# A selective-scan layer and a combining stage: later dt·u, gated transposes one step sooner, matmul operands filled to 128 rows, last columns copied in pairs, a residual sum moved in front

## The chip, the cores and the metric

The kernel runs on one core of one Trainium2 chip. The metric is the device time of one execution, in microseconds (us). The kernel before takes 9580.48 us, the median of three runs (9578.88 to 9583.94).

## What is computed

The input is `x` of shape (2, 64, 64, 256), in float32. Four layers follow one another: an attention over the 4096 positions of each image, a Fourier convolution, a selective scan (Mamba mixer) and a whitening. The change touches the third, and the stage that adds up its four results:

```python
# mixer: 8 sequences (2 images x 4 orders of reading) of 4096 positions
proj = x @ W_in.T; hs, gate = split(proj, 2)           # 512 channels each
hs = silu(causal_conv4(hs) + conv_b)                   # u
dt_r, Bm, Cm = split(hs @ W_x.T, [16, 32])             # 16 columns each
dt = softplus(dt_r @ W_dt.T + b_dt)                    # W_dt has 16 columns
state = exp(dt * A) * state + dt * B_t * u             # 16 states per channel, step by step
y = (state . C_t + hs * D) * silu(gate); return y @ W_out.T
# combining: h_i = x_i + mixer(rmsnorm(x_i)), o = sum of the 4 rmsnorm(h_i), flipped back, / 4
# then layernorm(o), then whitening over groups of 16 channels
```

## The kernel before

**Scan layer (`mamba`).** The 8 sequences are cut into 64 chunks of 512 positions (`NC` = 64, `T` = 512). A chunk takes 32 steps (`STEPS`); step k handles state k mod 16 of two of the four blocks of 128 channels. All five engines run the same loop over chunks and steps, each with its own work for step k, tied by semaphores. Each engine executes in the order written.

- VectorE (DVE): at 22 of the 32 steps ("owned") it multiplies dt·u by B (L1301, twice) and runs two scans (L1320). At the 10 steps of `POOLED` (2, 4, 7, 9, 12, 18, 20, 23, 25, 28) GpSimd has made the product, and DVE only scans (L1313, twice). `read_y` (L1328) multiplies the gate by the summed y ahead of steps 3 and 19.
- TensorE (PE): `spread` for step k+1 copies one row of B to all 128 partitions in PSUM (matmul of `pick_sb` and `parts`, bfloat16 in three parts, 48 rows, L1054). It can start when the scan of step k-1 has freed the buffer, and DVE needs it after the scan of step k. `add_y` for step k-3 transposes and adds `hc` (L1073). After these the PE does the piece of the next or the last chunk's other work that `PIECES` gives to this step: HS at 0 to 3, CONV at 4 to 11, gated transposes YT2 at 12 and 13, XP at 14 and 15, OUT at 16 to 18, DT at 19 to 22, YT0 (gated transposes, L1000) at 23 and 24, GATE at 25 to 28. Two PSUM banks take turns (`BANK`), so a piece waits until ScalarE has emptied the piece before the last one. The DT pieces multiply 16 rows (`rest[BCR:BCR+RK]`, `w_dt`) in float32.
- ScalarE (ACT): empties each piece one step later; `decay` and `decay_to_psum` make exp(dt·A) three steps and one step ahead (L1205, L1193); `carry_on` copies the last column of step k-1's two scan results into `carry` (L1211). DVE's scan of step K waits until the carry of step K-4 is taken, since `h` has four buffers. At the end of step 24 comes `softplus_ln` (L1186).
- GpSimd (POOL): `times_c` multiplies h by C (L1372, `hc`) at every step; `times_b` makes the product for a pooled step three steps ahead, after that step's `times_c` (L1363, `bu`). `dt_step` 0 at step 25 issues the DMA that adds two halves of dt (L1351); `dt_step` 1 to 4 at steps 27 to 30 wait for it and make du = dt·u of the next chunk (L1356).
- SyncE (SP) loads the rows of B and C, one issue for each, waiting for POOL to free the buffers.

```python
if k + BU_AHEAD in POOLED:                                  # POOL, step k, after times_c
    times_b(c, p, k + BU_AHEAD)
if k + BU_AHEAD - STEPS in POOLED and not last:             # k = 31: the product for step 2
    times_b(c + 1, 1 - p, k + BU_AHEAD - STEPS)
for i, at in enumerate(DT_STEPS): ...                       # then dt_step
```

**Combining (`combine_and_whiten`, first block).** 64 tiles of 128 positions. For tile n: SP loads five blocks; the PE flips three orders and adds the residual (`gather`, PSUM sets of three, done up to three tiles ahead); POOL adds the residual to the first order (`add_residual`, `co_h`, L1635); ACT squares and sums the four (`squares`, L1592) and takes the root (L1596); DVE takes reciprocals (L1525), sums four scaled orders into `acc` (L1533, L1536), and does the statistics and centring of earlier tiles; POOL makes `y` from `acc` (L1648) and, at the end, the shifted result of tile n-2 (L1643). POOL's turn n is: y(n), which waits for acc(n), then the residual sum of tile n+2, then the shift of tile n-2.

Of the kernel before, what the change touches and what calls it, by code (L numbers as in the profile page):

```python
# [1934 lines left out]
```

## Time and profile before

| | |
|---|---|
| median of three runs | 9580.48 us |
| the profiled execution: own time, span | 9573.12 us, 9571.1 us |
| granted TensorE clock, mean over the span | 0.902 of 2.4 GHz |
| busy: PE, DVE, ACT, POOL | 8598.3, 7460.1, 5642.2, 6861.0 us |
| first scan of the scan layer, end of its last | 2104.5, 9088.6 us from the start |
| chunks of the scan layer | 64 |
| combining: first and last y (L1648) | 9126.76, 9398.17 us |

Times in the trace are from the start of the span. The scan layer takes about 73% of it. Busy times of engines overlap; a matmul's shown length includes its pipeline, so that an engine can be shown busy while its next instruction has already begun.

### The profile page before, as it was taken

How to read it: one execution, taken by the hardware profiler on the slowest of the kernel's cores; microseconds unless marked ns; L12 is line 12 of the kernel's file. 1: busy time of each engine (PE TensorE's matmuls, PEld its weight loads, DVE VectorE, ACT ScalarE, POOL GpSimd, SP SyncE). 2: the span in 40 equal slices, each digit the busy share in tenths (PEclk: the TensorE clock that was granted, in tenths of full speed). 3: DMA queues.
4: the chain of work that ended last, by engine and by line, in shares of the span. 5: the costliest groups of instructions: out<-in, count | busy, mean ns of one | idle time of the engine just before them, and what ended most of it. 6: DMA issues, size and time to landing. Idle time of an engine off the chain costs nothing. (4 is left out here: it accounts for less than half of the span.)

```text
span 9571.1 us, 146569 instructions
## 1 busy us (share of the span) xinstructions
PE 8598.3 (90%) x39122; PEld 5471.8 (57%) x39122; DVE 7460.1 (78%) x8582; ACT 5642.2 (59%) x10464; POOL 6861.0 (72%) x3316
## 2 busy tenths in 40 slices
PE   8999998978989989899998898998989989899778
PEld 2774676645555555555555555555555555555557
DVE  7005201239999999999999999999999999999965
ACT  1222122346766777767777667776777776777653
POOL 0000000129999999999999999999999999999941
PEclk9999999988888898889888888888889888888899
DMA  0000001433444344434334443343433444344342
GB/s 25 13 13 27 9 13 32 138 107 117 123 122 123 120 121 124 122 121 123 121 121 123 123 121 120 122 123 121 123 120 121 123 122 123 120 120 124 111 150 67
DMA packets 610448, 984.76 MB, mean 103 GB/s; under 512 B 60275, under 2 KB 245591, under 8 KB 600423
## 3 DMA queue, kind: packets, MB, share of 16 engines
q1 hardware_dynamic: 600471, 908.49, 29.6%
q0 software_dynamic: 9216, 67.11, 3.8%
q8 instruction: 356, 5.83, 0.2%
q14 instruction: 405, 3.32, 0.1%
HBM read 811.79 MB, written 96.47 MB: 95 GB/s over the span
## 5 line engine op out<-in xcount | busy, mean ns | idle before, releaser
L1372 POOL TENSOR_TENSOR mm_hc<-mm_h,mm_c 128x1024 f32<-128x1024 f32 x2048 | 4819.2, 2379 | 222.7 <-DVE mm_h L1320 194.7
L1320 DVE TENSOR_TENSOR_SCAN mm_h<-mm_da,mm_carry,mm_p_q 128x512 f32<-128x512 f32 x2816 | 3443.0, 1264 | 0.0
L1073 PE MATMUL mm_p_y<-mm_ident,mm_hc 128*128 128x128 f32 x16384 | 2524.9, 304 | 5.3 <-POOL mm_hc L1372 5.3
L1073 PEld LDWEIGHTS mm_p_y<-mm_ident,mm_hc 128*128 128x128 f32 x16384 | 2066.9, 156 | 644.2 <-issue 559.6
L1301 DVE TENSOR_TENSOR mm_p_q<-mm_du,mm_p_q 128x512 f32<-128x512 f32 x2816 | 1791.4, 682 | 213.3 <-PE mm_p_q L1054 115.2
L1205 ACT ACTIVATE mm_da<-mm_dt,mm_a 128x512 f32<-128x512 f32 x2816 | 1872.0, 714 | 30.4 <-DMA mm_dt<-mm_sp_e 20.2
L1313 DVE TENSOR_TENSOR_SCAN mm_h<-mm_p_q,mm_carry,mm_bu 128x512 f32<-128x512 f32 x1280 | 1561.9, 1262 | 164.3 <-POOL mm_bu L1363 103.6
L1363 POOL TENSOR_TENSOR mm_bu<-mm_du,mm_b 128x1024 f32<-128x1024 f32 x640 | 1512.2, 2363 | 3.2 <-DMA mm_b<-bc 3.2
L1211 ACT ACTIVATE mm_carry<-mm_h,mm_keep_now 128x2 f32<-128x2 f32 x2047 | 597.3, 292 | 1219.2 <-DVE mm_h L1320 879.5
L1054 PE MATMUL mm_p_q<-mm_parts,mm_pick 48*128 48x512 bf16 x1408 | 593.6, 422 | 578.8 <-DVE mm_h L1320 411.4
L1193 ACT ACTIVATE mm_p_q<-mm_dt,mm_a 128x512 f32<-128x512 f32 x1280 | 857.2, 680 | 268.9 <-DVE mm_p_q L1301 268.5
L1054 PEld LDWEIGHTS mm_p_q<-mm_parts,mm_pick 48*128 48x128 bf16 x1408 | 131.9, 94 | 1513.4 <-DVE mm_h L1320 733.9
L1043 PE MATMUL mm_p_w<-mm_hs,mm_taps 128*128 128x512 f32 x2048 | 962.9, 593 | 0.0
L234 PE MATMUL at_p_all<-at_v,at_probs 128*128 128x257 f32 x4096 | 931.3, 381 | 11.9 <-DVEq L305 11.9
L354 POOL COPY at_qnow<-at_qa 128x512 bf16 x16 | 9.7, 609 | 1255.3 <-PE at_p_all L220 658.9
L297 DVE RECIPROCAL at_recip<-at_p_all 128x4 f32<-128x4 f32 x16 | 2.9, 182 | 1106.8 <-PE at_p_all L234 1106.8
L234 PEld LDWEIGHTS at_p_all<-at_v,at_probs 128*128 128x128 f32 x4096 | 778.4, 190 | 151.5 <-ACT at_probs L342 19.6
L342 ACT ACTIVATE at_probs<-at_p_all 128x1024 f32<-128x1024 f32 x256 | 260.4, 1023 | 865.2 <-PE at_p_all L220 865.2
L1043 PE MATMUL mm_p_w<-mm_xn,mm_w_in 128*128 128x512 f32 x1024 | 556.9, 672 | 26.8 <-DVE mm_carry L1286 26.7
L1043 PE MATMUL mm_p_w<-mm_w_in,mm_xn 128*128 128x512 f32 x1024 | 493.9, 606 | 59.0 <-ACT mm_yg L1148 58.8
L1043 PEld LDWEIGHTS mm_p_w<-mm_hs,mm_taps 128*128 128x128 f32 x2048 | 349.3, 190 | 249.3 <-issue 249.3
L1043 PE MATMUL mm_p_w<-mm_w_out,mm_yg 128*128 128x256 f32 x2016 | 474.1, 384 | 1.2 <-ACT mm_out L1163 1.2
(232 smaller groups left out, 9432.1 us busy)
## 6 DMA issues: line engine op xcount, KB each, us to landing
mm_c<-bc SPq DMA_DIRECT2D x2048, 256.0 KB, 3.2
mm_b<-bc SPq DMA_DIRECT2D x640, 256.0 KB, 3.5
mm_dt<-mm_sp_e POOLq DMA_DIRECT2D x64, 1024.0 KB, 7.8
xn<-fc_xn SPq DMA_DIRECT2D x256, 128.0 KB, 2.1
mm_xn<-xn SPq DMA_DIRECT2D x64, 512.0 KB, 4.4
mix<-mm_out SPq DMA_DIRECT2D x128, 256.0 KB, 3.6
co_xo<-mix SPq DMA_DIRECT2D x128, 256.0 KB, 2.8
at_xT<-in_xT SPq DMA_DIRECT2D x4, 2048.0 KB, 10.4
```

The costliest lines, as they stand in the source:

```text
L234: mm = nc.tensor.matmul(ps[:, 4 + g, 0:C + 1], probs[:, j % 2, r, g * P:(g + 1) * P], v_sb[:, jb, :], start=(jb == 0), stop=(jb == TILES - 1))
L1043: mm = nc.tensor.matmul(o, a, b, start=start, stop=stop)
L1054: nc.tensor.matmul(p_q[:, slot(p, k, "spread"), :], pick_sb[:, n, :], parts[:, p, :], start=True, stop=True).then_inc(s_bb, 1)
L1073: mm = nc.tensor.matmul(y_block(tb, j), hc[:, k % HB, j, tb * P:(tb + 1) * P], ident_sb[:, :], is_transpose=True, start=False, stop=(k % N ...
L1193: nc.scalar.activation(p_q[:, slot(p, k, j), :], dt[:, p, cb, :], ACT.Exp, scale=a_sb[:, cb * NS + k % NS:cb * NS + k % NS + 1]).then_inc( ...
L1205: nc.scalar.activation(da[:, k % 4, j, :], dt[:, p, cb, :], ACT.Exp, scale=a_sb[:, cb * NS + k % NS:cb * NS + k % NS + 1]).then_inc(s_da, 1)
L1211: nc.scalar.activation(carry[:, 1 - p, k, :], h[:, k % 4, :, T - 1], ACT.Copy, scale=keep_now[:, 1 - p:2 - p]).then_inc(s_carry, 1)
L1301: nc.vector.tensor_tensor(p_q[:, slot(p, k, j), :], du[:, p, 2 * q + j, :], p_q[:, slot(p, k, "spread"), :], ALU.mult).then_inc(s_bu, 1)
L1313: nc.vector.tensor_tensor_scan(h[:, k % 4, j, :], p_q[:, slot(p, k, j), :], bu[:, i % 2, j, :], carry[:, p, k, j:j + 1], ALU.mult, ALU.add ...
L1320: nc.vector.tensor_tensor_scan(h[:, k % 4, j, :], da[:, k % 4, j, :], p_q[:, slot(p, k, j), :], carry[:, p, k, j:j + 1], ALU.mult, ALU.add ...
L1363: nc.gpsimd.tensor_tensor(bu[:, i % 2, :, :], du[:, p, 2 * q:2 * q + 2, :], b_sb[:, i % BRING:i % BRING + 1, :].broadcast_to([P, 2, T]), A ...
L1372: nc.gpsimd.tensor_tensor(hc[:, k % HB, :, :], h[:, k % 4, :, :], c_sb[:, k % CRING:k % CRING + 1, :].broadcast_to([P, 2, T]), ALU.mult).t ...
```

## The change

1. The four dt·u steps of POOL go from steps 27 to 30 to steps 28 to 31; the DMA stays at step 25.
2. The gated transposes YT0 go from steps 23 and 24 to steps 22 (behind the last DT piece) and 23. Step 24 has no piece then.
3. The operands of three kinds of matmul are filled with zero rows: the spread of B (48 to 128), the two subtractions of `minus` (48 to 128), the DT pieces (16 to 112). Four memsets, and larger loads of `pick` (48 to 128 rows) and `w_dt` (16 to 112 rows), come at the layer's start.
4. `carry_on` does nothing at even k and copies the columns of k-1 and k together at odd k.
5. In combining, POOL's turn n begins with the residual sum of tile n+2, and y(n) follows.

```diff
-  [(DT0 + i, (19 + i, 1)) for i in range(4)] + [(YT0, (23, 1)), (YT0 + 1, (24, 1))]
+  [(DT0 + i, (19 + i, 1)) for i in range(4)] + [(YT0, (22, 1)), (YT0 + 1, (23, 1))]
...
-    DT_STEPS = (25, 27, 28, 29, 30)
+    DT_STEPS = (25, 28, 29, 30, 31)
...
-        pick_sb = m.sb("pick", [BR, NS, P], BF16)
+        pick_sb = m.sb("pick", [P, NS, P], BF16)
...
-        hi, mid, parts = m.sb("hi", [BR, T], BF16), m.sb("mid", [BR, T], BF16), m.sb("parts", [BR, 2, T], BF16)
-        minus = m.sb("minus", [BR, 2, BCR + RK], BF16)
+        hi, mid, parts = m.sb("hi", [P, T], BF16), m.sb("mid", [P, T], BF16), m.sb("parts", [P, 2, T], BF16)
+        minus = m.sb("minus", [P, 2, BCR + RK], BF16)
...
-            sp.dma_start(w_dt[BCR:BCR + RK, :], w_dtT).then_inc(s_w, 16)
+            sp.dma_start(w_dt[0:BCR + RK, :], w_dtT).then_inc(s_w, 16)
...
-                return [(w, w_dt[BCR:BCR + RK, cb * P:(cb + 1) * P], rest[BCR:BCR + RK, :], True, True)]
+                return [(w, w_dt[0:BCR + RK, cb * P:(cb + 1) * P], rest[:, :], True, True)]
...
             def carry_on(c, p, k):
 
+                if k % 2 == 0:
+                    return
                 act.wait_ge(s_scan, (c * STEPS + k) * 2 + 4)
-                nc.scalar.activation(carry[:, 1 - p, k, :], h[:, k % 4, :, T - 1], ACT.Copy,
-                                     scale=keep_now[:, 1 - p:2 - p]).then_inc(s_carry, 1)
+                at = (k - 1) % 4
+                nc.scalar.activation(carry[:, 1 - p, k - 1:k + 1, :], h[:, at:at + 2, :, T - 1], ACT.Copy,
+                                     scale=keep_now[:, 1 - p:2 - p]).then_inc(s_carry, 2)
...
+            for zeros in (hi[:, :], mid[:, :], parts[:, :, :], rest[0:C0, :]):
+                nc.vector.memset(zeros, 0.0).then_inc(s_taps, 1)
...
                 def body(n, r, quarter, s):
+                    if inside(n, 0, 2):
+                        add_residual(n + 2, (r + 2) % 4, quarter + (r + 2) // 4)
                     pool.wait_ge(s_acc, n * 4 + 20)
                     nc.gpsimd.tensor_tensor(y[:, r, :], acc[:, r, :], wf4[:, :], ALU.mult).then_inc(s_y, 1)
-                    if inside(n, 0, 2):
-                        add_residual(n + 2, (r + 2) % 4, quarter + (r + 2) // 4)
```

## Rows read from the trace of the kernel before

**Rows 1.** Windows: engines' busy time (instructions), then granted clock, DMA share, GB/s
```profile
2104.00:9089.00 6985.00, 6251.61 (x28020) 3853.67 (x28020) 6670.57 (x7038) 4924.57 (x8852) 6609.05 (x3005) 0.88 0.40 121
9110.00:9400.00 290.00, 211.73 (x891) 164.11 (x892) 190.06 (x574) 165.87 (x702) 150.52 (x190) 0.97 0.46 147
```
**Rows 2.** Groups on DVE, 2104 to 9089: busy, mean ns, idle before by releaser
```profile
L1301 DVE TENSOR_TENSOR mm_p_q<-mm_du,mm_p_q 128x512 f32<-128x512 f32 x2815 | 1790.8, 682 | 144.0 <-PE mm_p_q L1054 115.2 <-POOL mm_du L1356 17.4 <-issue 10.6
L1313 DVE TENSOR_TENSOR_SCAN mm_h<-mm_p_q,mm_carry,mm_bu 128x512 f32<-128x512 f32 x1280 | 1561.9, 1262 | 164.3 <-POOL mm_bu L1363 103.6 <-ACT mm_p_q L1193 59.6
```
**Rows 3.** Timeline of DVE in one chunk: start, length, idle before by releaser
```profile
5023.16 1.29 DVE L1301 TENSOR_TENSOR mm_p_q<-mm_du,mm_p_q 128x512 f32<-128x512 f32 x2 [0.61 <-PE mm_p_q L1054]
...
5037.18 2.46 DVE L1313 TENSOR_TENSOR_SCAN mm_h<-mm_p_q,mm_carry,mm_bu 128x512 f32<-128x512 f32 x2 [0.95 <-ACT mm_p_q L1193]
5039.56 1.27 DVE L1301 TENSOR_TENSOR mm_p_q<-mm_du,mm_p_q 128x512 f32<-128x512 f32 x2
...
5043.09 1.27 DVE L1301 TENSOR_TENSOR mm_p_q<-mm_du,mm_p_q 128x512 f32<-128x512 f32 x2
...
5081.76 2.46 DVE L1313 TENSOR_TENSOR_SCAN mm_h<-mm_p_q,mm_carry,mm_bu 128x512 f32<-128x512 f32 x2 [0.70 <-POOL mm_bu L1363]
```
**Rows 4.** Windows inside one chunk: PE first, granted clock third from last
```profile
4979.00:4989.00 10.00, 7.11 (x40) 4.36 (x38) 10.00 (x12) 8.04 (x12) 10.00 (x5) 1.00 0.29 99
5010.00:5016.83 6.83, 6.27 (x34) 3.53 (x32) 6.83 (x8) 4.88 (x11) 6.68 (x4) 1.00 0.39 118
5016.83:5027.07 10.24, 10.24 (x32) 6.47 (x33) 9.63 (x11) 9.39 (x19) 10.24 (x5) 0.50 0.50 159
...
5043.00:5047.55 4.55, 2.19 (x14) 1.51 (x15) 4.55 (x7) 2.05 (x5) 4.55 (x4) 1.00 0.11 37
```
**Rows 5.** Timeline of PE: a DT piece, an add_y and a spread at half clock, GATE
```profile
5014.29 1.09 PE L1043 MATMUL mm_p_w<-mm_rest,mm_w_dt 16*128 16x512 f32 x2 [0.56 <-ACT mm_parts L1157]
...
5018.53 1.97 PE L1073 MATMUL mm_p_y<-mm_ident,mm_hc 128*128 128x128 f32 x8
...
5022.43 0.60 PE L1054 MATMUL mm_p_q<-mm_parts,mm_pick 48*128 48x512 bf16 x1
...
5035.81 1.88 PE L1043 MATMUL mm_p_w<-mm_w_in,mm_xn 128*128 128x512 f32 x4
```
**Rows 6.** Timeline of POOL: dt DMA at step 25, first dt·u, products for steps 2 on
```profile
5034.19 0.80 POOL L1351 DMA_DIRECT2D mm_dt<-mm_sp_e  x1
...
5041.96 1.27 POOL L1356 TENSOR_TENSOR mm_du<-mm_dt,mm_u 128x512 f32<-128x512 f32 x1 [2.26 <-DMA mm_dt<-mm_sp_e]
...
5056.11 2.37 POOL L1363 TENSOR_TENSOR mm_bu<-mm_du,mm_b 128x1024 f32<-128x1024 f32 x1
...
5090.84 9.33 POOL L1372 TENSOR_TENSOR mm_hc<-mm_h,mm_c 128x1024 f32<-128x1024 f32 x4
```
**Rows 7.** Group of POOL's dt·u over the scan layer
```profile
L1356 POOL TENSOR_TENSOR mm_du<-mm_dt,mm_u 128x512 f32<-128x512 f32 x256 | 324.7, 1269 | 156.3 <-DMA mm_dt<-mm_sp_e 156.3
```
**Rows 8.** Timeline of ACT between DT's last piece and the decay of step 28
```profile
5022.53 0.69 ACT L1143 ACTIVATE mm_dt<-mm_p_w,mm_bdt 128x512 f32<-128x512 f32 x1 [0.85 <-PE mm_p_w L1043]
...
5032.97 0.29 ACT L1211 ACTIVATE mm_carry<-mm_h,mm_keep_now 128x2 f32<-128x2 f32 x1
...
5036.48 1.28 ACT L1193 ACTIVATE mm_p_q<-mm_dt,mm_a 128x512 f32<-128x512 f32 x2
```
**Rows 9.** Timeline of one tile of combining
```profile
9252.22 0.83 POOL L1648 TENSOR_TENSOR co_y<-co_acc,co_wf 128x256 f32<-128x256 f32 x1 [1.97 <-DVE co_acc L1536]
...
9253.01 0.90 POOL L1635 TENSOR_TENSOR co_h<-co_xo 128x256 f32<-128x256 f32 x1
...
9253.94 0.42 ACT L1592 ACTIVATE co_sq<-co_h 128x256 f32<-128x256 f32 x1 [1.39 <-POOL co_h L1635]
...
9255.90 0.18 DVE L1525 RECIPROCAL co_rs<-co_rt 128x4 f32<-128x4 f32 x1 [1.39 <-ACT co_rt L1596]
...
9256.57 0.83 POOL L1648 TENSOR_TENSOR co_y<-co_acc,co_wf 128x256 f32<-128x256 f32 x1 [1.97 <-DVE co_acc L1536]
```

More of the change, by code:

```diff
@@ L776, in mamba @@
                                   + [(YT2, (12, 1)), (YT2 + 1, (13, 1)), (XP, (14, 2)), (OUT0, (16, 2)), (OUT1, (18, 1))]
-                                  + [(DT0 + i, (19 + i, 1)) for i in range(4)] + [(YT0, (23, 1)), (YT0 + 1, (24, 1))]
+                                  + [(DT0 + i, (19 + i, 1)) for i in range(4)] + [(YT0, (22, 1)), (YT0 + 1, (23, 1))]
                                   + [(GATE0 + i, (25 + i, 1)) for i in range(TB)])}
@@ L908, in _ @@
                 sp.dma_start(dst[sl], src).then_inc(s_w, 16)
-            sp.dma_start(w_dt[BCR:BCR + RK, :], w_dtT).then_inc(s_w, 16)
-            sp.dma_start(du[0:BR, 0, :, :].rearrange("p a n -> p (a n)"), pick[:, :, :].rearrange("p a n -> p (a n)")
+            sp.dma_start(w_dt[0:BCR + RK, :], w_dtT).then_inc(s_w, 16)
+            sp.dma_start(du[:, 0, :, :].rearrange("p a n -> p (a n)"), pick[:, :, :].rearrange("p a n -> p (a n)")
                          ).then_inc(s_w, 16)
@@ L977, in _ @@
             pe.wait_ge(s_w, 16 * NLOADS)
-            pe.wait_ge(s_taps, IB * TAPS + 3 + IB)
+            pe.wait_ge(s_taps, IB * TAPS + 9 + IB)
             def wait_bank(c, g, first=False, last=False):
@@ L1137, in empty @@
                     nc.scalar.copy(rest[C0:BCR + RK, :], p_w[C0:BCR + RK, BANK[g], :]).then_inc(s_wkf, 1)
-                    nc.scalar.copy(hi[:, :], p_w[0:BR, BANK[g], :]).then_inc(s_hi, 1)
+                    nc.scalar.copy(hi[0:BR, :], p_w[0:BR, BANK[g], :]).then_inc(s_hi, 1)
                 else:
@@ L1154, in part @@
                 if i == 0:
-                    nc.scalar.copy(mid[:, :], w).then_inc(s_hi, 1)
+                    nc.scalar.copy(mid[0:BR, :], w).then_inc(s_hi, 1)
                 else:
-                    nc.scalar.copy(parts[:, pn, :], w).then_inc(s_parts, 1)
+                    nc.scalar.copy(parts[0:BR, pn, :], w).then_inc(s_parts, 1)
             def empty_output(c, g, n):
@@ L1279, in _ @@
             nc.vector.tensor_copy(pick_sb[:, :, :].rearrange("p a n -> p (a n)"),
-                                  du[0:BR, 0, :, :].rearrange("p a n -> p (a n)")).then_inc(s_taps, 1)
+                                  du[:, 0, :, :].rearrange("p a n -> p (a n)")).then_inc(s_taps, 1)
             for i in range(IB):
@@ L1283, in _ @@
             for i in range(2):
-                nc.vector.tensor_scalar(minus[:, i, :], ident_sb[0:BR, 0:BCR + RK], ab_sb[0:BR, i:i + 1], None, ALU.mult).then_inc(s_taps, 1)
+                nc.vector.tensor_scalar(minus[:, i, :], ident_sb[:, 0:BCR + RK], ab_sb[:, i:i + 1], None, ALU.mult).then_inc(s_taps, 1)
             nc.vector.memset(hs[:, :, 0:TAPS - 1], 0.0).then_inc(s_taps, 1)
             nc.vector.memset(carry[:, 0, :, :], 0.0).then_inc(s_taps, 1)
-            dve.wait_ge(s_taps, IB * TAPS + 5 + IB)
+            for zeros in (hi[:, :], mid[:, :], parts[:, :, :], rest[0:C0, :]):
+                nc.vector.memset(zeros, 0.0).then_inc(s_taps, 1)
+            dve.wait_ge(s_taps, IB * TAPS + 9 + IB)
             dve.sem_inc(s_scan, 2)
@@ L1896, in by_block @@
         return v.reshape(IB, P, -1).transpose(1, 0, 2).reshape(P, -1)
-    d["w_inT"], d["w_dtT"], d["w_outT"] = m["W_in"].T, m["W_dt"].T, m["W_out"].T
+    d["w_inT"], d["w_outT"] = m["W_in"].T, m["W_out"].T
+    d["w_dtT"] = np.concatenate([np.zeros((RK + 5 * NS, I), np.float32), m["W_dt"].T], 0)
     d["conv_w"], d["conv_b"] = by_block(m["conv_w"]), by_block(m["conv_b"])
@@ L1905, in layouts @@
     d["split"] = np.concatenate([np.where(copy >= 1, -1, 0), np.where(copy >= 2, -1, 0)], 1).astype(np.float32)
-    d["pick"] = np.repeat(np.tile(np.eye(NS, dtype=np.float32), (3, 1))[:, :, None], P, 2)
+    rows = np.concatenate([np.tile(np.eye(NS, dtype=np.float32), (3, 1)), np.zeros((P - 3 * NS, NS), np.float32)], 0)
+    d["pick"] = np.repeat(rows[:, :, None], P, 2)
     d["keep"] = np.repeat((np.arange(SEQS * CHUNKS + 1)[None] % CHUNKS != 0).astype(np.float32), P, 0)
```

2 lines of the change are left out of this document (1 added, 1 removed).

## The prediction

> **What bounds the kernel now.** I read the stage windows first. The scan layer takes 6985 us for 64 chunks, 109.1 us each; DVE is busy 6670.6 of them, 104.2 a chunk, POOL 6609.1, 103.3 a chunk [rows 1]. So DVE is the bound, with 4.9 us idle a chunk, and POOL follows 1% behind it: whatever DVE gains, POOL may take back. Next the groups on DVE, whose releasers split the idle time, a 64th each [rows 2]: 115.2 us for the PE's spread of B, 1.80 a chunk; 103.6 for POOL's products, 1.62; 59.6 for ACT's decay, 0.93. About 0.5 is left (17.4 and 10.6 at a chunk's first step, small ones). The timeline of DVE places them: step 24 waits for the PE, step 28 for ACT, step 9 for POOL [rows 3]. An owned step takes 3.53 us (5039.56 to 5043.09), a pooled one 2.38 (5037.18 to 5039.56).
>
> Then why the three are late. **PE:** between 5010.00 and 5016.83 it is busy 6.27 of 6.83 us at full clock, and for the next 10.24 us the granted clock is 0.50, 1.2 instead of 2.4 GHz, although it is busy all the time [rows 4]. What it ran before that fall were XP's subtraction, adds of y and DT pieces of 16 rows [rows 5]. In it an add of y takes 1.97 us, where DVE's slack of a step is small, and the spread for step 24 begins at 5022.43, when DVE is already through with step 23. Other falls come after idleness: 2.19 busy of 4.55 us before 5047.55 [rows 4]. No DVE wait for the PE stands there. By the mean of 0.88 [rows 1] a quarter of the layer is at half clock, some 26 us a chunk, so three such falls a chunk. **POOL:** it waits 2.26 us for the dt DMA at step 27 [rows 6], 156.3 us in all, 2.4 a chunk [rows 7], and is then late through the pooled steps 2 to 9. **ACT:** it waits 0.85 us for the last DT piece and then has the softplus; its decay for step 28 is begun at 5036.48, and DVE scans at 5037.18 [rows 8, 3].
>
> In combining the tiles follow one another every 4.35 us, along a closed chain: acc(n), y(n) on POOL, the residual sum behind it (9253.01), ACT's squares (9253.94), DVE's reciprocal (9255.90), acc(n+1), y(n+1) at 9256.57 [rows 9]. No engine is busy more than 3.3 us a tile (PE 211.7/64; DVE 190.1/64 = 2.97, ACT 2.59, POOL 2.35) [rows 1].
>
> **Change 1, dt·u a step later.** times_c of step 28 moves into the wait for the DMA (issue 5034.19, landing 5041.96, 7.8 us; POOL's work between is then 0.8 + 3 x 2.33 = 7.8 [rows 6]), so that wait closes. The product for step 2 comes ahead of the fourth dt·u, since times_b stands before dt_step in the loop. It ended 16.5 us after the landing (5056.11 + 2.37) [rows 6]; it now ends 2.33 + 1.27 = 3.6 us earlier. The waits of 0.3 to 1 us at steps 2 and 9 are smaller than that. DVE's own need of dt·u at step 0 is two of the four: done some 4.9 us after the landing, at 5046.9, while DVE gets there at 5050.2, after three owned steps from 5039.56 [rows 3]. If that cover went, each us would be a us. Alone this is worth up to 1.6 us a chunk.
>
> **Change 3, filled rows.** A matmul streams the same columns, so in PE time I take nothing. Bounds: two DT matmuls 1.09 us for 512 columns [rows 5] against 0.94 for two of GATE's full-row ones (1.88 for four), so -0.15 for each of 4; above, nothing in a row is slower with 128 rows. What it may do is hold the clock: rows 4 and 5 show a dense PE that falls to half with 16-row work, while from 4979 to 4989 it holds 1.00 at 7.11 of 10.00 busy [rows 4]. I take it that rows count, as this is what is different, and that the fall near step 21 goes. DVE's 1.80 us for the PE become about 0.1; the bounds are 0 and 1.80. The Trainium skill (TensorE: Matmul & The Clock Gate, Part 1) lets the gate follow how busy the PE has been; read so, zero rows change nothing and the first rival holds. The fall with a PE busy 92% speaks against that reading.
>
> Start of the layer: the filled loads are 0.64 + 0.19 MB more. The dt DMA moves 1 MB in 7.8 us [rows 6], so at most 6, at least 0 behind other loads; with four memsets I take +4 us, once.
>
> **Change 2, YT0 a step sooner.** The same four transposes, at full clock half as long as a y add of eight (1.97 at half clock, so about 0.5). They stand ahead of the spread for step 24, and wait until ACT has emptied DT2, in its step 22. Queued behind them on the PE: that spread, the y add of step 20, and by that POOL's buffers (four deep). At full clock DT3 and DT2 are about 2 us earlier than the 5022.43 of rows 5, so I take no wait; bounds 0 and 0.6. ACT then has both copies ahead of the softplus: +0.5 us before it, -0.5 after it.
>
> **Change 4, pairs.** Between DT1 and step 28 four copies of 0.29 us fall away [rows 8], about 0.2 each with overlap, 0.8 in all; with the 0.85 us no longer waited for the PE [rows 8] and 0.2 from DT, ACT is 1.8 us earlier at 5036.48. DVE is there earlier too: by the 0.61 + 0.95 of this chunk [rows 3], 1.6. So the wait of 0.93 goes to about 0.1; bounds 0 and 0.9.
>
> **What is late next.** POOL. From its step 22 to the product of the next step 9 it has 17 times_c and 6 products of 2.33, four dt·u of 1.27, and an issue of 0.8: 59.5 us. DVE has 12 owned steps, 6 pooled ones, a read_y (about 1.2) and a loop end (0.4): 58.3. So POOL is some 1.2 us short at step 9, 1.0 with its operations' overlap. Idle time a chunk: 0.5 + 1.0 + 0.2 = 1.7 instead of 4.9, 3.2 less; x 63 = 202 us.
>
> **Change 5.** The residual sum of n+2 needs acc(n-2) and the loads alone, so it runs while POOL waited 1.97 us for acc [rows 9]. The squares then wait for the gather, three tiles ahead. The chain is broken, and the period becomes the busiest engine's, between 2.97 (DVE) and 3.3 (PE); I take 3.15. From (9398.17 - 9126.76)/63 = 4.31 that is 1.16 x 62 = 72 us; bounds 1.0 and 1.34 a tile, 62 to 83 us. The loads are 0.46 of the DMA time now [rows 1] and would be 0.63.
>
> **Sum.** 9573.1 (the profiled execution) - 202 - 72 + 4 = 9303; the median of the runs is 7.4 above that execution, so 9310 us.
>
> **Rivals.**
> - *The clock falls near step 21 all the same* (the change doesn't do what it says). For it: a zero row does no work. Against: the full clock in other dense stretches. POOL's 1.6 us go, the PE's 1.8 stay, and four transposes at half clock (1.0) come ahead of spread 24, of which 0.6 shows: 1.0 x 63 + 72 - 4 = 131 less, 9450. Chance 0.13.
> - *The fall moves to steps 24 to 26.* After DT3 no full-width product comes until GATE at 25, over two steps of DVE (one more than today after YT0), then GATE pieces take 3.8 instead of 1.9 and adds 2.0 instead of 1.1: +5.5 us over two steps, against a slack of one step, 3.5. So 2.0 us a chunk where it happens; in all of them 9310 + 126 = 9436, in half 9373. Chance 0.17. The Trainium skill (same page, Part 4) says that full clock doesn't engage for transposes; then this happens in every chunk. Here 4979 to 4989 is nothing but transposes and spreads for the most part, at 1.00, so I don't take it whole.
> - *Combining doesn't gain* (its loads or the gather bind at 4.3): 9382. Against it: PE and DVE both wait for acc or root today [rows 9]. Chance 0.06.
> - *Slower: the pairs hold DVE up.* DVE's scan 28 needs the carry of 24, now taken with 25 at 5032.97 instead of a copy earlier [rows 8]; scan 28 begins at 5037.18. The margin is 4.2 us, 2.6 with DVE 1.6 sooner. It decides once ACT is more than 2.6 us later, as in a softplus that waits; it must then cost over 4.4 us a chunk (202 + 72 over 63) to end above 9580: at 5 us, about 9625. Chance 0.03.
> - *No change to be measured* (within 0.2%, which is 19 us and about what a measurement of this kernel tells from nothing): the gains cancel. 0.02.
>
> My forecast has 0.59. Its own range is 9250 to 9365 (residual POOL wait 0 to 1.6, PE and ACT 0 to 0.5, tile period 2.97 to 3.3). The range for 8 in 10 takes in most of the second and all of the third: 9235 to 9405. Faster 0.94, same 0.02, slower 0.04 (the 0.03 and a mishap more).
>
> **What would show it.** In the trace after: chunks of about 105.9 us; no half clock at steps 20 to 23; DVE's idle time for the PE near 10 us instead of 115.2, for ACT under 15 instead of 59.6, for POOL's products near 65 instead of 103.6 and at step 9, none at step 2; POOL's wait for the dt DMA near 0 instead of 156.3; ACT's copies half as many; y of combining every 3.15 us. Wrong it would be by half clock at steps 21 to 26, by POOL operations longer than 2.33 us, or by a DVE scan released by `mm_carry`.

## The result, and the profile after

The changed kernel takes 9275.82 us (median of 4 runs, 9273.17 to 9278.48) against 9582.21 us (4 runs, 9578.88 to 9584.41): a ratio of 0.9681, 95% interval 0.9664 to 0.9697, 306 us less. The profiled execution took 9278.48 us, its span is 9276.4 us, and the mean granted clock 0.947 instead of 0.902.

From span to span it is 294.7 us. By first and last instruction of each stage that is +4.4 up to the first scan, -220.1 for the scan layer (6984.2 to 6764.1), +3.6 between the layers, -81.7 from the first y of combining to the last (271.4 to 189.7, or 4.31 to 3.01 a tile) and -0.9 at the end.

Stage windows of the kernel after: the scan layer and a piece of combining, then three inside one chunk, the columns as in [rows 1].
```profile
2108.80:8873.00 6764.20, 5574.07 (x28020) 3738.75 (x28020) 6648.16 (x7038) 4726.68 (x7827) 6606.22 (x3004) 0.94 0.42 125
8900.00:9120.00 220.00, 206.93 (x936) 178.80 (x937) 198.97 (x582) 171.79 (x705) 152.14 (x192) 0.95 0.60 192
4924.00:4933.90 9.90, 7.12 (x38) 4.23 (x35) 9.90 (x11) 8.02 (x16) 9.76 (x5) 1.00 0.59 167
4933.90:4944.00 10.10, 8.58 (x51) 6.05 (x52) 10.10 (x12) 10.07 (x16) 10.10 (x5) 1.00 0.41 131
4957.02:4967.26 10.24, 7.38 (x22) 5.00 (x23) 8.00 (x9) 2.95 (x7) 10.24 (x6) 0.50 0.30 103
```
In the layer DVE's idle time went from 314.4 us [rows 1] to 116.0 (6764.2 - 6648.2), 1.8 a chunk. The two 10 us stretches with the DT pieces, YT0 and GATE hold the full clock; before, the stretch behind DT was at 0.50 [rows 4]. The fall beside the chunk's end is still there.

Groups on DVE after, in the layer; they answer to [rows 2].
```profile
L1306 DVE TENSOR_TENSOR mm_p_q<-mm_du,mm_p_q 128x512 f32<-128x512 f32 x2816 | 1788.8, 681 | 132.1 <-POOL mm_du L1361 120.6 <-PE mm_p_q L1054 11.4
L1318 DVE TENSOR_TENSOR_SCAN mm_h<-mm_p_q,mm_carry,mm_bu 128x512 f32<-128x512 f32 x1280 | 1560.4, 1261 | 48.6 <-POOL mm_bu L1368 44.9 <-ACT mm_p_q L1193 0.4
```
The 120.6 us for dt·u hold one wait of 66.3 ahead of the layer's first scan, which is outside the layer as [rows 2] cut it. What is left, with 10.1 of the PE's, stands at the first step of a chunk: 64.3 us, at the 31 loop ends (the loop has two chunks). POOL's products went from 103.6 to 44.9 us (16 at step 4, 28 at step 9, none at step 2), ACT's decay from 59.6 to 0.4, the PE's spread from 115.2 to 11.4, of which 10.1 belong to that first step.

Timeline of DVE after, in one chunk: the scans of steps 4 and 9, the last scan, and the first product of the next chunk.
```profile
4871.04 2.46 DVE L1318 TENSOR_TENSOR_SCAN mm_h<-mm_p_q,mm_carry,mm_bu 128x512 f32<-128x512 f32 x2 [0.53 <-POOL mm_bu L1368]
...
4887.26 2.46 DVE L1318 TENSOR_TENSOR_SCAN mm_h<-mm_p_q,mm_carry,mm_bu 128x512 f32<-128x512 f32 x2 [0.79 <-POOL mm_bu L1368]
...
4959.12 2.44 DVE L1325 TENSOR_TENSOR_SCAN mm_h<-mm_da,mm_carry,mm_p_q 128x512 f32<-128x512 f32 x2
4963.80 1.29 DVE L1306 TENSOR_TENSOR mm_p_q<-mm_du,mm_p_q 128x512 f32<-128x512 f32 x2 [2.24 <-POOL mm_du L1361]
```
POOL is 0.53 and 0.79 us late at steps 4 and 9. At the chunk's end the scan is over at 4961.56 and the next product starts 2.24 us later.

Timeline of POOL after, from the dt DMA of that chunk; it answers to [rows 6].
```profile
4947.29 0.81 POOL L1356 DMA_DIRECT2D mm_dt<-mm_sp_e  x1
4947.90 7.21 POOL L1377 TENSOR_TENSOR mm_hc<-mm_h,mm_c 128x1024 f32<-128x1024 f32 x3
4955.14 1.28 POOL L1361 TENSOR_TENSOR mm_du<-mm_dt,mm_u 128x512 f32<-128x512 f32 x1
...
4958.68 1.27 POOL L1361 TENSOR_TENSOR mm_du<-mm_dt,mm_u 128x512 f32<-128x512 f32 x1
```
Three times_c fill the DMA's time and no wait is left; in sum 3.8 us of waiting for it instead of 156.3 [rows 7]. The second dt·u, the last that DVE needs at step 0, ends at 4959.95, ahead of the scan's end at 4961.56. So "released by `mm_du`" in the row above names the latest event that the profile shows, and not what DVE waited for.

Timeline of the PE after, around DVE's steps 21 to 24, and GATE; it answers to [rows 5].
```profile
4925.05 0.38 PE L1054 MATMUL mm_p_q<-mm_parts,mm_pick 128*128 128x512 bf16 x1
4925.26 1.03 PE L1073 MATMUL mm_p_y<-mm_ident,mm_hc 128*128 128x128 f32 x8
...
4929.14 1.02 PE L1043 MATMUL mm_p_w<-mm_rest,mm_w_dt 112*128 112x512 f32 x2
4930.00 1.04 PE L1073 MATMUL mm_p_y<-mm_ident,mm_hc 128*128 128x128 f32 x8
...
4933.87 0.66 PE L1000 MATMUL mm_p_w<-mm_ident,mm_gate 128*128 128x128 f32 x4 [1.97 <-ACT mm_sp_e L1144]
4934.36 0.38 PE L1054 MATMUL mm_p_q<-mm_parts,mm_pick 128*128 128x512 bf16 x1
...
4939.16 1.88 PE L1043 MATMUL mm_p_w<-mm_w_in,mm_xn 128*128 128x512 f32 x4
```
An add of y takes 1.03 us where it took 1.97 [rows 5]. YT0 does wait 1.97 us for ACT, with the spread for step 24 behind it, and DVE doesn't notice: no idle time stands at step 24.

Timeline of one tile of combining after; it answers to [rows 9].
```profile
9001.24 0.18 DVE L1530 RECIPROCAL co_rs<-co_rt 128x4 f32<-128x4 f32 x1
9001.91 0.83 POOL L1655 TENSOR_TENSOR co_y<-co_acc,co_wf 128x256 f32<-128x256 f32 x1 [0.55 <-ACT co_xs L1611]
9002.30 0.42 ACT L1597 ACTIVATE co_sq<-co_h 128x256 f32<-128x256 f32 x1
9003.57 0.72 POOL L1640 TENSOR_TENSOR co_h<-co_xo 128x256 f32<-128x256 f32 x1
9004.27 0.18 DVE L1530 RECIPROCAL co_rs<-co_rt 128x4 f32<-128x4 f32 x1
```
The reciprocals follow one another by 3.03 us, and the squares wait for nothing. What sets this period is the PE. Stage window of the middle of combining, then two rows of the PE inside the same tile:
```profile
8940.00:9060.00 120.00, 120.00 (x557) 105.30 (x556) 117.63 (x359) 105.80 (x435) 94.24 (x119) 1.00 0.68 218
9002.48 0.59 PE L1491 MATMUL co_p_h<-co_xo,co_flips 128*128 128x256 f32 x2
9002.91 0.59 PE L1492 MATMUL co_p_h<-co_xo,cw_ident 128*128 128x256 f32 x2
```
The PE is busy 120.00 of 120.00 us at the full clock. Its matmuls start 0.216 us apart without a break (two in 0.43, 9002.48 to 9002.91), and a tile has 14 of them: three pairs for `gather`'s flips, three pairs for its residual, one pair for the column sums. 14 x 0.216 = 3.02 us. DVE has 117.63 of 120.00 and so a little room. The PE is the bound.

### The profile page after: what moved, and what is told of

It is laid out like the page before. It is cut to its first block and busy times, and to the rows that moved or that the text cites. A ratio compares the mean times of both kernels' runs of the same rounds, so it can differ in the third digit from the quotient of the medians.

```text
span 9276.4 us, 145579 instructions
## 1 busy us (share of the span) xinstructions
PE 7908.0 (85%) x39122; PEld 5364.6 (58%) x39122; DVE 7438.7 (80%) x8586; ACT 5449.4 (59%) x9440; POOL 6859.0 (74%) x3316
## 5 line engine op out<-in xcount | busy, mean ns | idle before, releaser
L1073 PEld LDWEIGHTS mm_p_y<-mm_ident,mm_hc 128*128 128x128 f32 x16384 | 2043.3, 148 | 468.8 <-issue 353.0
L1073 PE MATMUL mm_p_y<-mm_ident,mm_hc 128*128 128x128 f32 x16384 | 2272.1, 285 | 6.6 <-POOL mm_hc L1377 6.4
L1306 DVE TENSOR_TENSOR mm_p_q<-mm_du,mm_p_q 128x512 f32<-128x512 f32 x2816 | 1788.8, 681 | 132.1 <-POOL mm_du L1361 120.6
L1318 DVE TENSOR_TENSOR_SCAN mm_h<-mm_p_q,mm_carry,mm_bu 128x512 f32<-128x512 f32 x1280 | 1560.4, 1261 | 48.6 <-POOL mm_bu L1368 44.9
L1054 PE MATMUL mm_p_q<-mm_parts,mm_pick 128*128 128x512 bf16 x1408 | 573.9, 408 | 833.1 <-DVE mm_h L1325 631.3
L1054 PEld LDWEIGHTS mm_p_q<-mm_parts,mm_pick 128*128 128x128 bf16 x1408 | 137.4, 98 | 1398.6 <-DVE mm_h L1325 978.0
L234 PEld LDWEIGHTS at_p_all<-at_v,at_probs 128*128 128x128 f32 x4096 | 777.6, 190 | 152.4 <-ACT at_probs L342 19.6
L1214 ACT ACTIVATE mm_carry<-mm_h,mm_keep_now 128x4 f32<-128x4 f32 x1023 | 303.4, 297 | 878.4 <-DVE mm_h L1325 629.1
L1043 PE MATMUL mm_p_w<-mm_w_in,mm_xn 128*128 128x512 f32 x1024 | 494.2, 605 | 64.3 <-ACT mm_gate L1130 62.9
```

The source lines that it names most:

```text
L234: mm = nc.tensor.matmul(ps[:, 4 + g, 0:C + 1], probs[:, j % 2, r, g * P:(g + 1) * P], v_sb[:, jb, :], start=(jb == 0), stop=(jb == TILES - 1))
L1043: mm = nc.tensor.matmul(o, a, b, start=start, stop=stop)
L1054: nc.tensor.matmul(p_q[:, slot(p, k, "spread"), :], pick_sb[:, n, :], parts[:, p, :], start=True, stop=True).then_inc(s_bb, 1)
L1073: mm = nc.tensor.matmul(y_block(tb, j), hc[:, k % HB, j, tb * P:(tb + 1) * P], ident_sb[:, :], is_transpose=True, start=False, stop=(k % N ...
L1214: nc.scalar.activation(carry[:, 1 - p, k - 1:k + 1, :], h[:, at:at + 2, :, T - 1], ACT.Copy, scale=keep_now[:, 1 - p:2 - p]).then_inc(s_ca ...
L1306: nc.vector.tensor_tensor(p_q[:, slot(p, k, j), :], du[:, p, 2 * q + j, :], p_q[:, slot(p, k, "spread"), :], ALU.mult).then_inc(s_bu, 1)
```

## The experiments

Each ratio is to the kernel before, run beside it. The trace's clock record gives, for every fall of the granted clock to 0.5, the time at which it begins; the table counts the falls of the 64 chunks by the DVE step they begin in, and has the layer's length (first scan to end of last).

| kernel | 12 to 16 | 17 to 22 | 23 to 28 | half clock, us | layer, us |
|---|---|---|---|---|---|
| before | 59 | 62 | 5 | 1638 | 6984.2 |
| after | 8 | 1 | 20 | 744 | 6764.1 |
| fill_alone | 26 | 2 | 42 | 959 | 6898.3 |
| dtu_alone | 38 | 60 | 11 | 1393 | 6856.9 |
| combine_alone | 56 | 63 | 3 | 1608 | 6984.7 |
| after_unfilled | 38 | 55 | 6 | 1543 | 6870.6 |
| dtu_early | 24 | 2 | 32 | 935 | 6902.0 |
| dt_only_filled | 23 | 2 | 16 | 857 | 6785.9 |
| dt_48_rows | 17 | 1 | 32 | 761 | 6772.2 |
| yt0_late | 21 | 2 | 32 | 785 | 6774.6 |
| single_carry | 25 | 1 | 29 | 806 | 6764.3 |
| loop_of_four | 21 | 2 | 33 | 782 | 6768.7 |
| pooled_shifted | 64 | 2 | 5 | 986 | 6799.4 |
| pooled_shifted_loop4 | 64 | 2 | 3 | 1021 | 6766.0 |

Between steps 29 and 1, the chunk's end, each of them has 62 to 64 falls more. At steps 2 to 5, which the table leaves out, fill_alone has about 25 and dtu_early about 27, every other kernel at most 4. The counts are of one execution each. Kernels within 8 us of the kernel after have 17 to 25 falls at steps 12 to 16 where it has 8 (dt_48_rows, yt0_late, single_carry, loop_of_four), so differences of that size carry no time by themselves.

**One part alone.** fill_alone has the filled rows and nothing else of the change (YT0, the copies and combining are as before too), dtu_alone the later dt·u, combine_alone the new order of combining.
```diff
# fill_alone, against the kernel after
-    DT_STEPS = (25, 28, 29, 30, 31)
+    DT_STEPS = (25, 27, 28, 29, 30)
...
# dtu_alone, against the kernel before
-    DT_STEPS = (25, 27, 28, 29, 30)
+    DT_STEPS = (25, 28, 29, 30, 31)
# combine_alone, against the kernel before
+                    if inside(n, 0, 2):
+                        add_residual(n + 2, (r + 2) % 4, quarter + (r + 2) // 4)
                     pool.wait_ge(s_acc, n * 4 + 20)
                     nc.gpsimd.tensor_tensor(y[:, r, :], acc[:, r, :], wf4[:, :], ALU.mult).then_inc(s_y, 1)
-                    if inside(n, 0, 2):
-                        add_residual(n + 2, (r + 2) % 4, quarter + (r + 2) // 4)
```


> The kernel before with the operands filled to 128 (DT: 112) rows and nothing else. Theory (rows hold the clock): no half clock at steps 21 to 24, DVE's idle time for the PE falls from 115 us to under 20 us; with POOL unchanged the waits for its products grow from 104 us to about 150 us, since POOL is then what is late, so the time falls by 50 to 90 us, to about 9510 us (ratio 0.991 to 0.995). Rival (a zero row does no work, the moved transposes and the pairs freed the PE): half clock where it was, time 9582 to 9590 us, the 4 us more at the start of the layer included.

> The kernel before with the dt*u steps at 28 to 31 and nothing else. Theory (the wait for the dt DMA made POOL late): POOL's wait for the DMA falls from 156 us to under 20 us, DVE's wait for products at steps 2 and 9 from 104 us to under 10 us, its waits for the PE stay near 115 us or grow a little; time falls by about 1.6 us a chunk, 100 us, to 9480 us (ratio 0.989 to 0.991). Rival (POOL is late by its own load, not by the DMA): the wait moves to the pooled steps 4 to 12, less than 40 us gained, 9545 us or more.

> The kernel before with the residual sum in front of y in combining and nothing else. Theory (the chain y, residual sum, squares, root, reciprocal, acc set the period): the scan layer as before, y every 3.0 us instead of 4.31 us, time down by 80 us, to 9502 us (ratio 0.9915). Rival (the period fell in the changed kernel because the scan layer's end left the stores or loads in another state): less than 20 us.

Measured: fill_alone 9489.6 us, 0.9903 (0.9887 to 0.9920), 92 less; dtu_alone 9449.6 us, 0.9865 (0.9849 to 0.9882), 133 less; combine_alone 9494.8 us, 0.9910 (0.9893 to 0.9926), 87 less, with y every 3.00 us and an unchanged layer. The three add up to 312 us, the whole change is 306. So the parts hardly depend on one another in sum, and there is nothing left over for the pairs and YT0.

Groups on DVE in fill_alone, columns as in [rows 2].
```profile
L1303 DVE TENSOR_TENSOR mm_p_q<-mm_du,mm_p_q 128x512 f32<-128x512 f32 x2816 | 1788.4, 681 | 125.4 <-POOL mm_du L1358 72.7 <-issue 29.5 <-PE mm_p_q L1054 19.6
L1315 DVE TENSOR_TENSOR_SCAN mm_h<-mm_p_q,mm_carry,mm_bu 128x512 f32<-128x512 f32 x1280 | 1561.7, 1262 | 183.2 <-POOL mm_bu L1365 157.2 <-ACT mm_p_q L1193 25.9
```
The wait for the PE went from 115.2 to 19.6 us and the falls at steps 17 to 22 from 62 to 2: the filling does hold the clock there. Of the 19.6 us, 18.0 are a new wait at step 5, in the chunks whose clock falls at step 3. But POOL's products take 157.2 instead of 103.6: of the 129.3 us that filling took from the PE's wait and ACT's (95.6 + 33.7), POOL takes 53.6 back.

Groups on DVE and of POOL's dt·u in dtu_alone.
```profile
L1301 DVE TENSOR_TENSOR mm_p_q<-mm_du,mm_p_q 128x512 f32<-128x512 f32 x2816 | 1790.3, 681 | 182.8 <-POOL mm_du L1356 103.3 <-PE mm_p_q L1054 76.4 <-issue 2.6
L1313 DVE TENSOR_TENSOR_SCAN mm_h<-mm_p_q,mm_carry,mm_bu 128x512 f32<-128x512 f32 x1280 | 1559.0, 1259 | 64.0 <-ACT mm_p_q L1193 57.1 <-POOL mm_bu L1363 6.7
L1356 POOL TENSOR_TENSOR mm_du<-mm_dt,mm_u 128x512 f32<-128x512 f32 x252 | 321.0, 1274 | 6.0 <-DMA mm_dt<-mm_sp_e 5.7
```
The DMA wait is gone and with it POOL's 103.6 (6.7). The PE's went from 115.2 to 76.4 as well, which neither theory had; the falls at steps 12 to 16 are 38 instead of 59.

**One part taken out.** after_unfilled is the kernel after with the rows of the kernel before; dtu_early is the kernel after with dt·u at its old steps.

> The changed kernel with the operands at 48 and 16 rows as before, all other parts of the change kept. Theory (rows hold the clock): half clock at steps 21 to 24 in nearly all chunks, DVE waits for the PE there by 100 us or more, more than before by the transposes ahead of spread 24; time 9275 + 60 to 150 us, about 9390 us. Rival (zero rows do no work): 9270 to 9276 us, no later than the changed kernel, the start of the layer 4 us shorter.

> The changed kernel with the dt*u steps back at 27 to 30. Theory (POOL is now what is late, so its wait for the DMA counts in full): POOL waits for the dt DMA by 140 us again, DVE's waits for products rise from 45 us to 150 us or more, time 9276 + 110 to 150 us, about 9400 us. Rival (with the clock held the moved steps matter little): under 9330 us.

after_unfilled: 9377.8 us, 0.9782 (0.9765 to 0.9798), 102 more than after. dtu_early: 9414.0 us, 0.9829 (0.9813 to 0.9846), 138 more. Either part is worth about the same with and without the rest. DVE's group of products in after_unfilled:
```profile
L1304 DVE TENSOR_TENSOR mm_p_q<-mm_du,mm_p_q 128x512 f32<-128x512 f32 x2816 | 1790.0, 681 | 257.3 <-PE mm_p_q L1054 135.5 <-POOL mm_du L1359 120.4
```
Windows of one chunk in it, up to a fall of the clock and behind it:
```profile
4960.00:4970.25 10.25, 9.69 (x56) 7.38 (x55) 9.70 (x11) 6.43 (x12) 10.09 (x5) 1.00 0.38 116
4970.25:4983.90 13.65, 13.65 (x38) 7.28 (x39) 9.86 (x11) 9.64 (x18) 12.04 (x6) 0.50 0.39 128
```
DVE's step 24 in the same chunk:
```profile
4982.10 1.29 DVE L1304 TENSOR_TENSOR mm_p_q<-mm_du,mm_p_q 128x512 f32<-128x512 f32 x2 [3.47 <-PE mm_p_q L1054]
```
The PE is busy 9.69 of 10.25 us, the clock falls all the same, and DVE waits 3.47 us at step 24. Of its 135.5 us for the PE, 119.2 stand at step 24. That is the cost which the filling takes away. Of dtu_early, the group of POOL's dt·u shows the other cost:
```profile
L1361 POOL TENSOR_TENSOR mm_du<-mm_dt,mm_u 128x512 f32<-128x512 f32 x252 | 321.5, 1276 | 150.6 <-DMA mm_dt<-mm_sp_e 150.6
```
and DVE's wait for products is 178.9 us there, instead of 44.9.

**Which rows.** dt_only_filled fills the DT pieces alone; pick, hi, mid, parts and minus have 48 rows again, so spreads and subtractions do. dt_48_rows has all of the change, but the DT pieces have 48 rows (64 to 111) instead of 112.
```diff
# dt_only_filled, against the kernel after
-        pick_sb = m.sb("pick", [P, NS, P], BF16)
+        pick_sb = m.sb("pick", [BR, NS, P], BF16)
...
# dt_48_rows, against the kernel after
-                return [(w, w_dt[0:BCR + RK, cb * P:(cb + 1) * P], rest[:, :], True, True)]
+                return [(w, w_dt[C0:BCR + RK, cb * P:(cb + 1) * P], rest[C0:BCR + RK, :], True, True)]
```


> The changed kernel with the DT pieces at 112 rows but the spreads of B and the subtractions back at 48. Theory (the 16-row DT pieces made the fall at step 21, the spreads matter little): no half clock at steps 21 and 22, more at 23 and 24 and at 13 and 14 than in the changed kernel (20 and 7 chunks of 64); 9276 to 9290 us. Rival (it is the 48-row spreads that lowered the clock): half clock at 21 in most chunks, DVE waits for the PE by over 80 us, 9350 us or more.

> The changed kernel with the DT pieces at 48 rows (partitions 64 to 112) instead of 112; all else filled. Theory (the number of rows decides, not that they were few or where they lay): the clock lies between; half clock at steps 21 to 24 in some chunks, 9276 to 9330 us. Rival a (only the 16-row form at partition 96 was harmful): as the changed kernel, 9276 within 5. Rival b (anything but full height counts as the 16 rows did): half clock there in nearly all chunks, 9350 us or more.

dt_only_filled 9298.1 us, 0.9706 (0.9689 to 0.9722); dt_48_rows 9283.8 us, 0.9694 (0.9678 to 0.9710). They have the falls at steps 17 to 22 in 2 and 1 of 64 chunks. So filling the DT pieces alone is enough to hold the clock near step 21, and 48 rows, with the spreads filled, are as good there as 112. That 48 would come out in between, as one theory had it, missed. Its falls there are rival a's, while its time is 8 us above the kernel after where that rival had 5 at most. Rows of the PE in dt_48_rows:
```profile
4927.96 1.09 PE L1043 MATMUL mm_p_w<-mm_rest,mm_w_dt 48*128 48x512 f32 x2 [0.71 <-ACT mm_parts L1157]
4928.99 0.39 PE L1054 MATMUL mm_p_q<-mm_parts,mm_pick 128*128 128x512 bf16 x1
```
The pair takes 1.03 us to the next start, as the 16-row pair does in [rows 5] (the next start there is 5015.32, shown further down). So it is not by being shorter that the filled pieces hold the clock. Three things remain that these runs don't tell apart: that the rows are more than 16, that they start at partition 64 or 0 and not at 96, and that of the rows added those of `rest` at partitions 64 to 95 hold B and C, not zeros (the added rows of `w_dt` are zero in every form). Nor does any run fill the spreads while the DT pieces stay at 16 rows, so whether that alone would hold the clock is not shown. DVE's group of products in dt_only_filled:
```profile
L1306 DVE TENSOR_TENSOR mm_p_q<-mm_du,mm_p_q 128x512 f32<-128x512 f32 x2816 | 1790.0, 682 | 145.0 <-POOL mm_du L1361 122.4 <-PE mm_p_q L1054 13.3 <-DVE mm_h L1318 9.3
```
The filled spreads and subtractions are worth the other 22 us: without them DVE has 21.0 us of small waits at step 21 (the last two items but for 1.5 us) and 8.6 for ACT. The clock also falls at steps 12 to 16 in 23 chunks instead of 8, but that isn't the reason: 8.5 of the 21.0 us stand in chunks without such a fall, and single_carry, with 25 such falls, waits 1.8 us at step 21. That each 48-row spread takes 0.1 us more of the PE (last section) may be; it was not tried by itself.

**The small parts.** yt0_late puts YT0 back, single_carry copies the columns one at a time, as the kernel before.
```diff
# yt0_late, against the kernel after
-[(YT0, (22, 1)), (YT0 + 1, (23, 1))]
+[(YT0, (23, 1)), (YT0 + 1, (24, 1))]
# single_carry, against the kernel after
-                if k % 2 == 0:
-                    return
...
```


> The changed kernel with YT0 back at steps 23 and 24. Theory (the move is worth nothing by itself once the clock holds): within 10 us of 9276 us; DVE's slack at spread 24 grows from 0.7 us, ACT's decay for step 28 comes 0.3 to 0.5 us later, so that DVE waits for it by 10 to 25 us, part of which POOL's waits at steps 4 and 9 give back. Rival (the move is what keeps the clock up or ACT in time): half clock at steps 23 to 26 in most chunks, 30 us slower or more.

> The changed kernel with the last columns copied one step at a time as before. Theory (ACT's slack at step 28 was won by the pairs: 0.04 us mean now): DVE waits at step 28 by 0.4 to 0.7 us a chunk, 25 to 45 us in all, of which POOL's waits at steps 4 and 9 (45 us now) give back a half: 9285 to 9300 us. Rival (the 0.85 us that ACT no longer waits for the PE are enough): within 5 us of 9276.

yt0_late 9280.1 us, 0.9685 (0.9669 to 0.9701): the difference of 4 us is within the intervals, and the wait for ACT of 10 to 25 us that was expected is 0.7 us. Other waits did move: POOL waits 24.2 us for the dt DMA instead of 3.8, DVE 64.6 for products instead of 44.9 and 48.9 at the loop ends instead of 64.3, and nothing of it is left in the time. single_carry 9276.0 us, 0.9683 (0.9667 to 0.9699), no difference, where 9285 to 9300 was expected. Its DVE scans on a POOL product:
```profile
L1315 DVE TENSOR_TENSOR_SCAN mm_h<-mm_p_q,mm_carry,mm_bu 128x512 f32<-128x512 f32 x1280 | 1561.0, 1262 | 58.5 <-POOL mm_bu L1365 32.4 <-ACT mm_p_q L1193 25.3 <-ACT mm_carry L1211 0.3
```
The pairs do take away a wait for ACT of 25 us, but POOL's products are then 12.5 us later (44.9 against 32.4) and the chunk's end 8. A wait of DVE gives POOL time to catch up, and when it goes POOL's share comes back. The rival named the time rightly, but not for its reason: ACT is late here without the pairs.

**What is left in the kernel after.** loop_of_four unrolls four chunks to a loop instead of two, with two chunks more behind the loop, so that there are 15 loop ends instead of 31; pooled_shifted gives POOL its products one step later, where it has been late.
```diff
# loop_of_four, against the kernel after
-            with eng.Fori(0, (NC - 2) // 2) as i:
-                body(i * 2 + 1, 1, i, False, False)
-                body(i * 2 + 2, 0, i + 1, False, False)
+            with eng.Fori(0, (NC - 4) // 4) as i:
+                for j in range(1, 5):
+                    body(i * 4 + j, j % 2, i * 2 + j // 2, False, False)
+            for c in (NC - 3, NC - 2):
+                body(c, c % 2, c // 2, False, False)
# pooled_shifted, against the kernel after
-    POOLED = (2, 4, 7, 9, 12, 18, 20, 23, 25, 28)
+    POOLED = (2, 5, 8, 10, 13, 18, 20, 23, 25, 28)
```


> The changed kernel, whose loop over chunks holds four chunks on PE, ACT, DVE and POOL instead of two; the work is the same. Theory (DVE's 2.1 us ahead of the first multiplication after every loop end are the loop end itself, and not the dt*u that the profile names): 16 such waits fewer, 33 us less idle there, of which POOL's waits at steps 4 and 9 take back 5 to 15: 9250 to 9262 us. Rival (DVE waits for dt*u): the wait is then there at every chunk start or stays where it was, 9276 us within 5.

> The changed kernel with the pooled steps 4, 7, 9, 12 at 5, 8, 10, 13; POOL's work is the same. Theory (what remains is POOL being late by 1 us where pooled steps stand close together, while over a whole chunk it has less to do than DVE): DVE's waits for products, 45 us, go to under 12 us, time 9235 to 9250 us. Rival (POOL is the bound over the whole chunk): the waits move to other pooled steps, within 8 us of 9276.

> The same with four chunks in a loop trip. Theory (POOL took back what half as many loop ends gave, and with the pooled steps further apart it no longer does): 30 us less than the shifted kernel, 9205 to 9220 us. Rival (POOL is the bound over the whole chunk): no gain over the shifted kernel, or none of both.

loop_of_four: 9279.1 us, 0.9687 (0.9671 to 0.9703), no gain, where 9250 to 9262 was expected. Its DVE groups:
```profile
L1308 DVE TENSOR_TENSOR mm_p_q<-mm_du,mm_p_q 128x512 f32<-128x512 f32 x2816 | 1789.7, 682 | 101.0 <-POOL mm_du L1363 97.9 <-PE mm_p_q L1056 2.9
L1320 DVE TENSOR_TENSOR_SCAN mm_h<-mm_p_q,mm_carry,mm_bu 128x512 f32<-128x512 f32 x1280 | 1562.1, 1263 | 84.4 <-POOL mm_bu L1370 82.4 <-ACT mm_p_q L1195 0.4
```
The waits at the first step halve (64 to 32 us, 2.1 at each loop end and none elsewhere), so they belong to the loop's end and not to dt·u. POOL takes it all back, 82.4 instead of 44.9.

pooled_shifted: 9312.8 us, 0.9725 (0.9709 to 0.9741), 37 more than after, where a gain was expected. Its DVE groups:
```profile
L1306 DVE TENSOR_TENSOR mm_p_q<-mm_du,mm_p_q 128x512 f32<-128x512 f32 x2816 | 1787.2, 679 | 172.0 <-POOL mm_du L1361 117.0 <-PE mm_p_q L1054 53.5
L1318 DVE TENSOR_TENSOR_SCAN mm_h<-mm_p_q,mm_carry,mm_bu 128x512 f32<-128x512 f32 x1280 | 1557.7, 1257 | 26.0 <-ACT mm_p_q L1193 13.9 <-POOL mm_bu L1368 8.7
```
POOL's part came as meant, 44.9 to 8.7. But now the clock falls at steps 12 to 16 in every chunk (64, after: 8), and DVE waits 53.5 us for the PE (34.3 at step 21, 16.2 at step 16) and 13.9 for ACT. Both edits together (pooled_shifted_loop4) give 9273.4 us, 0.9683 (0.9667 to 0.9700), which can't be told from the kernel after; 9205 to 9220 was expected. But against pooled_shifted it is 39 us less, where 30 was expected, and POOL's products stay at 8.8 us. The same unrolling is worth nothing where POOL is late (loop_of_four) and its full worth where POOL is not: that is the best evidence here for POOL taking back what DVE gains. No version tried beats it.

## Why the prediction was right, and where its steps missed

The forecast was 9310 us, 0.37% above the 9275.8 measured, and inside both ranges. By its own terms, for the profiled execution (9303 forecast, 9278.5 measured):

- **Scan layer**, -202 forecast, -220.1 measured. Idle time of DVE a chunk: 1.7 forecast, 1.81 measured (116.0/64), made up otherwise: the loop's end 1.0 (0.5 forecast), POOL 0.70 (1.0 forecast), the rest 0.1 (0.2 forecast). The idle time lost is 198.4 us; 22.4 us more came off DVE's busy time, 6670.6 to 6648.2, while the lengths of its instructions in the groups are the same within 2 us each. An instruction that follows without a wait begins 0.08 us before the shown end of the one ahead (2.46 after 5037.18 against 5039.56 in [rows 3]); every wait that goes saves that too. The sum counted idle time only.
- **Change 1**, right in mechanism, and the sizes of DMA wait and cover as forecast. "Up to 1.6 us a chunk" alone was too little: 127 us, 2.0 a chunk, because the PE's wait fell too (115.2 to 76.4). The falls at steps 12 to 16 went from 59 to 38 with it; why is open.
- **Change 3**: that the filling removes the fall near step 21 was right, 1 fall of 64 is left, and the first rival fell with fill_alone. That rows are what counts there is only in part shown: 48 are as good as 112, and place and content of the rows changed with their number. "In PE time I take nothing" missed for the spreads: see below; that did not set the end anywhere. The Trainium skill (TensorE: Matmul & The Clock Gate, Part 1) lets the clock follow how busy the PE has been. By the shown busy time alone the runs don't agree: in after_unfilled the PE was busy 9.69 of the 10.25 us ahead of a fall, and DT pieces of 48 rows, which take as long as those of 16 (1.03 us a pair), hold the clock. The measurement decides: the form of the operands counts besides.
- **Rival 2** happened in part: falls at steps 23 to 28 in 20 of 64 chunks (before 5), all 20 at step 23, which the prediction had named as a sign of being wrong. Its price was wrong. It gave 2.0 us for each such chunk, 40 us here, and DVE waits 1.3 us in all for the PE outside the first step. The slack was sized as one step; the spread for step 24 is, as a mean over the chunks, ready 0.7 us ahead of DVE, where it came 1.0 us late before, and later adds of y at half clock stayed hidden. What the Trainium skill says on the same page, Part 4, no full clock for transposes, isn't seen in these mixes: the stretch with YT0 and GATE stays at 1.00, and in 44 of 64 chunks no fall begins at steps 23 to 28. Transposes alone are not shown: from 4979 to 4989, which the prediction called transposes and spreads for the most part, the PE also runs a CONV piece of 1.88 us.
- **Change 2**, no wait taken: right for DVE, though the PE waits 1.97 us for ACT there in nearly every chunk, past the bound of 0.6. Its worth, 4 us by yt0_late, is not told from nothing.
- **Change 4**, the decay wait to about 0.1 a chunk: 0.4 us in the whole layer, right. That this makes the layer shorter missed: nothing, by single_carry, as POOL takes it back.
- **What is late next**: POOL at step 9, yes, but also at step 4; 44.9 us instead of 65. The loop's end was put at 0.5 and is 1.0 a chunk. Before, it cost 27.9 us over 31 loop ends, 0.9 each, and now 2.1 each. In fill_alone and dtu_alone it is 1.2 and 1.3, in after_unfilled, dtu_early, yt0_late and single_carry 1.4 to 1.8. The cause is open.
- **Change 5**: period 3.15 forecast, 3.01 measured, -81.7 for -72. The chain was broken as told, and the period is the busiest engine's, which is the PE. The size was off: 3.3 was shown busy time in a stretch with pauses, where a pair of matmuls is shown with 0.59 us and the next starts after 0.43; 14 starts of 0.216 us are 3.02. The term took the middle of 2.97 and 3.3.
- **Layer start**: +4 forecast, +4.4 measured, but not shown to be its cause: combine_alone, which changes nothing ahead of that point, has its first scan at 2111.6, later still, and fill_alone, with all the filled loads and memsets, at 2105.1 (before 2104.5).

The rest is the step from execution to median: +7.4 taken, -2.7 found, 10 us of the 34 in all.

Not tried: what at the loop's end costs DVE 2.1 us; why moved products or a later dt·u change the clock at steps 12 to 16, and the early dt·u with filled rows at step 3; which of number, place and content of the DT rows holds the clock.

## What to carry to other kernels

Where the clock falls with a PE that is busy, look at the rows of the operands ahead of the fall. Filling the contraction with zero weights cost nothing in time here and held the clock. Where an engine is 1% behind the bound, a wait taken from the bound comes back as that engine's: move its work into its own waits first (dt·u, the residual sum), and only what remains after that is a gain. An engine's shown busy time over a stretch with waits is a poor guess of its period once the waits go; count its starts. A fall of the clock costs what the slack behind it lets through: three that DVE doesn't see cost less than one that it does.

## What the runs showed of the hardware

- Two DT matmuls, start to the next instruction's start at full clock: 1.03 us with 16 rows, 0.86 with 112 (4929.14 to 4930.00 above). From a spread to the add of y behind it 0.32 us with 48 rows, 0.21 with 128 (4925.05 to 4925.26). In the DT pieces 48 rows were as slow as 16 (4927.96 to 4928.99). The kernel before:
```profile
5012.32 0.39 PE L1054 MATMUL mm_p_q<-mm_parts,mm_pick 48*128 48x512 bf16 x1
5012.64 1.09 PE L1073 MATMUL mm_p_y<-mm_ident,mm_hc 128*128 128x128 f32 x8
...
5015.32 0.39 PE L1054 MATMUL mm_p_q<-mm_parts,mm_pick 48*128 48x512 bf16 x1
```
  with the DT pair at 5014.29 in [rows 5]. The Trainium skill (TensorE: Matmul & The Clock Gate, Why this matters for your kernels) takes one matmul of 32 rows for as long as one of 128; that is not so here at 16 and 48 rows, where a pair of DT pieces is longer by 0.17 us and a spread by 0.11.
- The clock fell at steps 17 to 22 in 55 to 63 of 64 chunks with 16-row DT pieces, and in 1 or 2 with 48 or 112 rows (the rows of `w_dt` added are zero in both; of the rows of `rest` added, those at partitions 64 to 95 are not).
- A loop's end holds DVE up by 0.9 us before and by 2.1 after, with the same loop.
- Matmul records of 256 columns in float32 start 0.216 us apart at the full clock, 14 to a tile of combining, with the PE busy 120.00 of 120.00 us.
